# Strassen-like quads: the weight and activation sums move from GpSimd to VectorE, with six rows in flight and another order of products

**Profile.** The page is one execution under the profiler, slowest core; times in us unless marked ns, Lnnn a source line. Parts: engine busy times, 40 slices in busy tenths (PEclk is TensorE's granted clock), DMA queues, the critical chain, the costliest instruction groups (busy, mean ns, idle before and its releaser), DMA issues.

```text
span 1402.1 us, 18614 instructions; the slowest of 8 cores (1384.4 to 1402.1 us)
## 1 busy us (share of the span) xinstructions
PE 1307.3 (93%) x5920; PEld 581.8 (41%) x5920; DVE 952.1 (68%) x1317; ACT 511.3 (36%) x874; POOL 411.1 (29%) x226
## 2 busy tenths in 40 slices
PE   4999999999969999999996999999998799999999
PEld 2444444444424334444442434344443344344444
DVE  5565665618976676787897676688789576767730
ACT  5544444303224444342313444443331344442210
POOL 0111111000527666000072666500007276650000
PEclk9999999999989999999998999999999899999999
DMA  9688878964421221563431222258362212213221
GB/s 239 137 182 176 198 152 172 206 199 106 121 60 61 91 87 64 165 165 123 126 83 62 89 83 69 90 158 186 95 146 59 78 63 89 90 61 107 75 69 59
DMA packets 80016, 162.71 MB, mean 116 GB/s; under 512 B 31664, under 2 KB 34736, under 8 KB 79792
## 3 DMA queue, kind: packets, MB, share of 16 engines
q1 hardware_dynamic: 45216, 130.05, 29.7%
q0 software_dynamic: 9360, 25.17, 11.9%
q10 hardware_dynamic: 25344, 6.29, 2.6%
HBM read 146.81 MB, written 33.55 MB: 129 GB/s over the span
## 4 chain that ended last, share of the span: by engine, by line
PE 64%; DVE 15%; issue 8%; DVEq 7%; ACT 5%; DMA 1%; ACTq 1%; SPq 0%; POOLq 0%
PE ps L406 17%; PE ps_o L489 16%; PE ps L396 12%; PE ps L400 11%; PE ps_o L496 5%; DVE h_act L765 5%; DVEq L732 3%; DVE work L725 3%; PE ps_o L406 3%; DVE work L733 2%; DVE work L762 2%; ACT work L596 2%; DVEq L738 1%; DVE work L723 1%; DVE work L739 1%
## 5 line engine op out<-in xcount | busy, mean ns | idle before, releaser
L489 PE MATMUL ps_o<-wd_bf,h_act 128*128 128x512 bf16 x1536 | 350.0, 385 | 17.7 <-DVE xres L796 17.7
L489 PEld LDWEIGHTS ps_o<-wd_bf,h_act 128*128 128x128 bf16 x1536 | 151.9, 99 | 205.9 <-issue 32.9
L396 PE MATMUL ps<-xn,ring 128*128 128x512 f16 x896 | 220.0, 390 | 4.7 <-DMA ring<-w_gu 4.5
L400 PE MATMUL ps<-xn,ring 128*128 128x512 f16 x896 | 217.7, 387 | 0.0
L596 ACT COPY work<-ps 128x512 f32<-128x512 f32 x216 | 122.9, 587 | 230.6 <-DVE h_act L765 158.7
L762 DVE TENSOR_TENSOR work<-work,ps 128x512 f32<-128x512 f32 x144 | 98.1, 682 | 146.1 <-ACT work L596 129.1
L406 PE MATMUL ps<-x_all,work 128*128 128x512 f16 x576 | 143.8, 395 | 49.8 <-ACT work L596 49.8
L765 DVE SCALAR_TENSOR_TENSOR h_act<-work 128x512 bf16<-128x512 f32 x108 | 158.8, 1471 | 8.5 <-DVE work L762 1.4
L570 ACT ACTIVATE work<-work 128x512 f32<-128x512 f32 x64 | 40.3, 630 | 318.8 <-DVE work L739 318.6
L406 PE MATMUL ps<-x_all,ring 128*128 128x512 f16 x576 | 142.0, 379 | 0.0
L318 POOL TENSOR_TENSOR work<-ring 128x1024 f16<-128x1024 f16 x36 | 77.0, 2138 | 219.7 <-PE ps L406 212.0
(11 more groups left out here) (66 smaller groups left out, 1399.8 us busy)
## 6 DMA issues: line engine op xcount, KB each, us to landing
ring<-gu_bfd SPq DMA_DIRECT2D x72, 512.0 KB, 5.0
ring<-kr_bfd SPq DMA_DIRECT2D x48, 512.0 KB, 4.9
xres<-x_tm SPq DMA_DIRECT2D x64, 256.0 KB, 4.8
out_tm<-xres SPq DMA_DIRECT2D x64, 256.0 KB, 4.4
x_all<-x_tm SPq DMA_DIRECT2D x28, 512.0 KB, 7.4
ring<-w_gu POOLq DMA_DIRECT2D x24, 512.0 KB, 11.4
gu_bfd<-ring SPq DMA_DIRECT2D x24, 512.0 KB, 7.5
ring<-w_kr POOLq DMA_DIRECT2D x8, 512.0 KB, 7.7
```

The costliest lines, as they stand in the source:

```text
L396: ins = te.matmul(bank(kind, idx, 0), w[:, gc * D:(gc + 1) * D], xn[c % 2][:, gc, :], start=(gc == 0), stop=(gc == G - 1))
L400: ins = te.matmul(bank(kind, idx, 1), w[:, C + gc * D:C + (gc + 1) * D], xn[c % 2][:, gc, :], start=(gc == 0), stop=(gc == G - 1))
L489: te.matmul(ps_o[i % 2], h_act[c % 2][:, hg * TC + tt * D:hg * TC + (tt + 1) * D], wd_bf[:, half, hg * 512:(hg + 1) * 512], start=(hg == 0 ...
```

**Timings so far.**

- median of 3 runs: 1390.53 us (1389.43 to 1437.72)
- profiled execution, its time: 1403.69 us
- profiled execution, span of the slowest core (core 1): 1402.1 us
- spans of the cores: 1384.4 to 1402.1 us
- granted TensorE clock, die 0 / die 1: 0.976 / 0.988
- TensorE (PE) busy: 1307.3 us, 93%
- VectorE (DVE) busy: 952.1 us, 68%
- ScalarE (ACT) busy: 511.3 us, 36%
- GpSimd (POOL) busy: 411.1 us, 29%

**Task.**

```python
xn = layernorm(x)                                  # x: (8, 4096, 1024)
# attention: RWKV WKV recurrence over the 4096 steps, v = r
k = einsum('btc,hc->bth', xn, Wk); r = einsum('btc,hc->bth', xn, Wr)
y = wkv_scan(-exp(time_decay), time_first, k, r)   # stable scan with running maximum
attn = einsum('bth,ch->btc', sigmoid(r) * y, Wo)
# feed-forward, int weights times 1/127, hidden 3072
gate = einsum('bsd,hd->bsh', xn, w_gate / 127); up = einsum('bsd,hd->bsh', xn, w_up / 127)
ffn = einsum('bsh,dh->bsd', silu(gate) * up, w_down / 127)
out = x + attn + ffn
```

**Modification.**

- The eight sums for a pair's activations and a quad's weights are issued on VectorE (`x_sums`, `w_sums`) and not on GpSimd. The sums for quad qd+1 stand at the head of quad qd on VectorE; those of a pass's first quad and the activation sums stand in the last three steps of the odd chunk before it.
- Rows of quads go through six buffers: the four of the ring and the first half of the second output buffer `outp[1]`, which is idle in the quads. Semaphores and slots are counted by slot.
- The fourteen products of a quad have another order, with both products on s1 early, and VectorE's and ScalarE's steps follow it.

```diff
--- before.py
+++ after.py
@@ -69,6 +69,20 @@
             RING.append(("q", h0, c0))
             RING_END.append(PPQ * (QP * (c0 // 2 - 1) + h0 // 2 + 1))
 NU = len(RING)
+RING_SLOT = []
+RING_TURN = []
+RING_LAST = []
+for n0, (kind0, row0, c0) in enumerate(RING):
+    if n0 < NS:
+        s0 = n0 % R
+    elif kind0 == "kr":
+        s0 = row0 % R
+    else:
+        s0 = row0 % (R + 2)
+    seen0 = [n1 for n1 in range(n0) if RING_SLOT[n1] == s0]
+    RING_SLOT.append(s0)
+    RING_TURN.append(len([n1 for n1 in seen0 if n1 >= NS]) + 1)
+    RING_LAST.append(seen0[-1] if seen0 else None)
 
 
 def build_nc():
...
@@ -160,7 +174,9 @@
         bank_w = ps_o
 
         def row_w(n):
-            return ring[n % R] if RING[n][0] == "kr" else ring[n % R].bitcast(F16)
+            slot = RING_SLOT[n]
+            w = ring[slot] if slot < R else outp[1][:, (slot - R) * 2048:(slot - R + 1) * 2048]
+            return w if RING[n][0] == "kr" else w.bitcast(F16)
 
         def row_parts(n):
             return row_w(n).rearrange("p (m k j) -> p m k j", m=2, k=2)
@@ -176,7 +192,7 @@
         def loaded(n):
             if n < NS:
                 return sem[f"ldc{n % R}"], 16 * (n // R + 1)
-            return sem[f"ldb{n % R}"], 16 * ((n - NS) // R + 1)
+            return sem[f"ldb{RING_SLOT[n]}"], 16 * RING_TURN[n]
 
         def unit_done(n):
             return sem[{"gu": "t_u", "kr": "t_r", "q": "t_p"}[RING[n][0]]], RING_END[n]
@@ -229,9 +245,12 @@
                     res_load(i)
                 def row_load(n):
                     kind, row, c = RING[n]
-                    sy.wait_ge(*unit_done(n - R))
+                    if RING_SLOT[n] >= R:
+                        sy.wait_ge(sem["t_out"], 8 * c)
+                    if RING_LAST[n] is not None:
+                        sy.wait_ge(*unit_done(RING_LAST[n]))
                     sy.dma_start(out=row_w(n), in_=(kr_bfd if kind == "kr" else gu_bfd)[row]
-                                 ).then_inc(sem[f"ldb{n % R}"], 16)
+                                 ).then_inc(sem[f"ldb{RING_SLOT[n]}"], 16)
 
                 for n in range(NS):
                     kind, row, c = RING[n]
@@ -308,47 +327,6 @@
                     wd_second(k)
                 wo_second()
 
-                def w_sums(qd):
-                    na, nb = RING_AT[("q", qd, 0)], RING_AT[("q", qd, 1)]
-                    a, b = row_parts(na), row_parts(nb)
-                    s1, s2, s4 = w_sum[0], w_sum[1], w_sum[2 + qd % 2]
-                    gp.wait_ge(*loaded(nb))
-                    if qd >= 1:
-                        gp.wait_ge(sem["t_p"], PPQ * (qd - 1) + 6)
-                    gp.tensor_tensor(out=s1, in0=b[:, :, 0, :], in1=b[:, :, 1, :],
-                                     op=Alu.add).then_inc(sem["g_s"], 1)
-                    gp.wait_ge(*loaded(na))
-                    gp.wait_ge(sem["g_s"], 4 * qd + 1)
-                    gp.tensor_tensor(out=s2, in0=s1, in1=a[:, :, 0, :],
-                                     op=Alu.subtract).then_inc(sem["g_s"], 1)
-                    gp.tensor_tensor(out=b[:, :, 0, :], in0=a[:, :, 0, :], in1=b[:, :, 0, :],
-                                     op=Alu.subtract).then_inc(sem["g_s"], 1)
-                    gp.wait_ge(sem["g_s"], 4 * qd + 2)
-                    gp.tensor_tensor(out=s4, in0=a[:, :, 1, :], in1=s2,
-                                     op=Alu.subtract).then_inc(sem["g_s"], 1)
-
-                for p in range(NPR):
-                    c = 2 * p + 2
-                    lo, hi = slice(0, G // 2), slice(G // 2, G)
-                    gp.wait_ge(sem["s_xt"], NT * (c + 2))
-                    flips_landed(gp, c)
-                    flips_landed(gp, c + 1)
-                    if p == 0:
-                        gp.wait_ge(sem["v_h"], 2 * HG)
-                    gp.tensor_tensor(out=x_sum[:, 0], in0=xn[1][:, lo, :], in1=xn[0][:, lo, :],
-                                     op=Alu.subtract).then_inc(sem["g_t"], 1)
-                    gp.wait_ge(sem["g_t"], 4 * p + 1)
-                    gp.tensor_tensor(out=x_sum[:, 1], in0=xn[1][:, hi, :], in1=x_sum[:, 0],
-                                     op=Alu.subtract).then_inc(sem["g_t"], 1)
-                    w_sums(QP * p)
-                    gp.tensor_tensor(out=x_sum[:, 2], in0=xn[1][:, hi, :], in1=xn[1][:, lo, :],
-                                     op=Alu.subtract).then_inc(sem["g_t"], 1)
-                    gp.wait_ge(sem["g_t"], 4 * p + 2)
-                    gp.tensor_tensor(out=x_sum[:, 3], in0=xn[0][:, hi, :], in1=x_sum[:, 1],
-                                     op=Alu.subtract).then_inc(sem["g_t"], 1)
-                    for qd in range(QP * p + 1, QP * (p + 1)):
-                        w_sums(qd)
-
             @blk.tensor
             def _(te):
                 def acquire(kind, idx):
@@ -419,6 +397,8 @@
                     xg, xu = bank_x(qd, 0), bank_x(qd, 1)
                     if k == 0:
                         flips_landed(te, c + 1)
+                        te.wait_ge(sem["v_zA"], G * (c + 1) - 1)
+                    if k == 1:
                         te.wait_ge(sem["v_zA"], G * (c + 1))
                     te.wait_ge(*loaded(na))
                     if qd >= 2:
@@ -428,39 +408,32 @@
                         te.wait_ge(sem["v_hq"], 4 * (qd - 2) + 3)
                     product(xu, a[:, 1, 0, :], b11, True, False)
                     if k == 0:
-                        te.wait_ge(sem["g_t"], 4 * p + 1)
-                    te.wait_ge(sem["g_s"], 4 * qd + 1)
+                        te.wait_ge(sem["v_t"], 4 * p + 4)
+                    te.wait_ge(sem["v_s"], 4 * qd + 1)
                     if qd >= 1:
-                        te.wait_ge(sem["v_cc"], CPQ * (qd - 1) + 4)
+                        te.wait_ge(sem["v_cc"], CPQ * (qd - 1) + 5)
                     product(bank_v[0], s1[:, 0, :], t1, True, False)
-                    if k == 0:
-                        te.wait_ge(sem["g_t"], 4 * p + 2)
-                    te.wait_ge(sem["g_s"], 4 * qd + 2)
+                    if qd >= 1:
+                        te.wait_ge(sem["v_cc"], CPQ * qd)
+                    product(bank_v[1], s1[:, 1, :], t1, True, False)
+                    te.wait_ge(sem["v_s"], 4 * qd + 3)
                     te.wait_ge(sem["s_cp"], CPQ * qd + 1)
                     product(xg, s2[:, 0, :], t2, False, False)
                     te.wait_ge(sem["s_cp"], CPQ * qd + 2)
                     product(xu, s2[:, 1, :], t2, False, False)
-                    if qd >= 1:
-                        te.wait_ge(sem["v_cc"], CPQ * qd)
-                    product(bank_v[1], s1[:, 1, :], t1, True, False)
                     if k == 0:
-                        te.wait_ge(sem["g_t"], 4 * p + 3)
-                    te.wait_ge(sem["g_s"], 4 * qd + 3)
+                        te.wait_ge(sem["v_add"], 8 * c)
+                    product(bank_w[0], a[:, 0, 1, :], b21, True, True)
                     te.wait_ge(sem["s_cp"], CPQ * qd + 3)
                     product(xg, b[:, 0, 0, :], t3, False, False)
                     te.wait_ge(sem["s_cp"], CPQ * qd + 4)
                     product(xu, b[:, 1, 0, :], t3, False, False)
-                    if k == 0:
-                        te.wait_ge(sem["v_add"], 8 * c)
-                    product(bank_w[0], a[:, 0, 1, :], b21, True, True)
-                    if k == 0:
-                        te.wait_ge(sem["g_t"], 4 * p + 4)
+                    product(bank_w[1], a[:, 1, 1, :], b21, True, True)
                     te.wait_ge(sem["s_cp"], CPQ * qd + 5)
                     product(xg, b[:, 0, 1, :], t4, False, True)
-                    te.wait_ge(sem["g_s"], 4 * qd + 4)
-                    te.wait_ge(sem["v_cc"], CPQ * qd + 1)
+                    te.wait_ge(sem["v_s"], 4 * qd + 4)
+                    te.wait_ge(sem["v_cc"], CPQ * qd + 2)
                     product(bank_v[0], s4[:, 0, :], b22, False, True)
-                    product(bank_w[1], a[:, 1, 1, :], b21, True, True)
                     te.wait_ge(sem["s_cp"], CPQ * qd + 6)
                     product(xu, b[:, 1, 1, :], t4, False, True)
                     te.wait_ge(sem["v_cc"], CPQ * qd + 3)
@@ -600,22 +573,22 @@
                                       scale=1.0 / 127.0).then_inc(sem["s_sq"], 1)
 
                     if qd >= 1:
-                        sc.wait_ge(sem["v_hq"], 4 * (qd - 1) + 2)
+                        sc.wait_ge(sem["v_hq"], 4 * (qd - 1) + 1)
                     copied(c1b[0], bank_x(qd, 0), 1)
                     copied(c1b[1], bank_x(qd, 1), 2)
                     if qd >= 1:
                         sc.wait_ge(sem["v_hq"], 4 * qd)
-                    copied(u2b[0], bank_x(qd, 0), 4)
-                    copied(u2b[1], bank_x(qd, 1), 5)
-                    copied(u3b[0], bank_x(qd, 0), 7)
-                    copied(u3b[1], bank_x(qd, 1), 8)
+                    copied(u2b[0], bank_x(qd, 0), 5)
+                    copied(u2b[1], bank_x(qd, 1), 6)
```

(72 more changed lines are left out.)

**Effect.** The kernel after takes 1298.95 us (median of 4 executions, 1298.6 to 1299.09) against 1389.98 us before (median of 4 executions, 1389.28 to 1437.72). One thing in the description of the change has to be put right: the two additional row buffers of 2048 elements take the whole of the second output buffer, not its first half.

A forecast was written before the change was run, and what follows sets the result against it. The prediction took TensorE to set the pace in the quads, kept waiting by late VectorE work. Winning 32 us in quads and 39 us at joins gave 1390.5 - 71 = 1320 us, range 1304 to 1343 us in 8 of 10 cases.

The forecast's parts named there:

- VectorE's stretched instructions: In the quads, VectorE's SBUF-to-SBUF combining instructions average 1471 ns, an addition over the same 128x512 682 ns, while GpSimd's sums run.
- both waits: TensorE's 49.8 us of waits on weight sums in the quads, and its 6.13, 1.32 and 4.93 us at a join.
- a 16-bit sum of 1024 elements: On VectorE in each quad, four such sums were to cost 2.7 us, or 5 us at twice the float32 cost.
- nothing in a quad should wait long: In the quads, sums made a quad ahead and VectorE's work under TensorE's 12.1 us for 56 matmuls should prevent long waits.
- the sum: Over the whole kernel, the gains in quads and at joins were to take 71 us off 1390.5, giving 1320 us.
- The quads: In the quads outside the three first ones, 32 of 35 us of TensorE's waiting were counted as won.
- The joins: At each of three joins, 13 of 16 us of waiting and slow matmuls were counted as won, 39 us in all.

**Why it was faster, and by more than forecast.**

**The main cause.** GpSimd's float16 sums kept VectorE's instructions with two SBUF inputs waiting, and VectorE's lateness made TensorE wait. The direct proof is the kernel after with nothing but the twelve activation sums given back to GpSimd: 1327.5 us against 1299.0. In its trace a scan of VectorE that takes 1.26 us by itself took 5.01 us while one GpSimd sum of 4.97 us ran, and the next two instructions, 0.75 us each by themselves, took 4.32 and 4.54 us. The sums were ready 27 us ahead of the first product that needs them, and TensorE waited for VectorE's residual addition and first weight sum instead. With independent GpSimd additions whose results nobody reads the kernel took 1336.6 us, and TensorE waited 24.3 us for VectorE. With all sums on GpSimd, and everything else as in the kernel after, it took 1360.4 us, 61 us more: the 48 us of the joins before and some 12 us more at the first quads, where with the new order GpSimd starts on its next sums while VectorE is still behind.

Lateness of GpSimd's results is not the cause in the kernel before either. On its core 4 the last activation sum ahead of the three passes ended at 382.8, 722.1 and 1063.6 us, and the first product with activation sums started at 397.95, 739.39 and 1081.26 us, 15 us later or more. In a steady quad, on core 1, the sum for the product at 787.39 us, which had waited 1.09 us, was ready at 781.35. The second of the three joins:

```profile
717.09 4.97 POOL L347 TENSOR_TENSOR x_all<-xn,x_all 128x2048 f16<-128x2048 f16 x1
```

```profile
739.39 1.03 PE L406 MATMUL ps<-x_all,work 128*128 128x512 f16 x4
```

The Trainium skill, page "SBUF — State Buffer", section "Who interferes with whom", says that a VectorE instruction with two SBUF inputs and a GpSimd instruction that reads SBUF take a shared port in turn, and that the second one is blocked until the first is done. The traces agree: the stretched instructions ended shortly behind the end of GpSimd's (0.5 to 1.1 us behind it in the kernel with the twelve sums), and additions with one input in PSUM kept their 682 ns.

**How much lay where.** Between two cores with spans of 1386.6 and 1297.5 us, 48 us were won at the three joins before the passes, 16 us each, and 41 us inside the passes, 1.24 us in each of 33 quads. The two parts answer to different pieces of the change. At the joins only the move off GpSimd helps. Inside a pass either piece closes the gap of 1.09 us: with the sums on GpSimd and the new order of products a quad took 12.09 us; with the sums on VectorE and the old order 12.34; before it was 13.33. That is why the pieces can't be added up. With the weight sums of the second to twelfth quads left on GpSimd the kernel took 1298.9 and 1299.1 us, as with everything moved; so, with the new order, it is the few sums ahead of a pass that had to go. The activation sums among them are worth 28.5 us; no run put only the first weight sums back.

**What the prediction had right.** It named VectorE's stretched instructions as the cause of both waits, allowed a 16-bit sum of 1024 elements the cost of 512 float32 elements or twice that (measured 0.68 us against 0.682, so the lower), and said that nothing in a quad should wait long (1.5 us of waits in the quads of all passes, where there were 49.8 us). It gave the new order of products and the two more rows no price of their own. In part that was luck: inside a pass the new order closes the gap by itself, so the 32 us that it counted there for the move would have come even with the sums on GpSimd.

The Trainium skill, page "VectorE: DVE Perf Modes", section "Mode 2×_1P — pack two bf16 into one 32-bit read", gives two-input instructions on 16-bit data two results in each cycle. The trace agrees: 1024 float16 elements in 0.68 us, 2048 in 1.22 us.

**The step that failed** is the sum: 71 us where 91 came, 1320 us forecast where 1299 was measured and 1304 was the lower bound. Two terms were too small.

- The quads: 32 us were counted, 41 came. The sum took the idle time of the trace, 1.09 us, as the price of a gap, and then a little less. A gap costs more than the idle time shown. A matmul is shown for 0.379 us, but in an unbroken row the next one starts after 0.216; at a gap the idle time is counted only from the end of the 0.379, so 0.16 us are lost besides. The distance from quad to quad, 13.33 us against the 12.1 us that the prediction itself had worked out for 56 matmuls, would have given 1.24 us and 41 us at once.
- The joins: 39 us were counted, 48 came, 16 at each. The prediction had read the 16 us (12.4 of waits and 3.6 of slow matmuls) off the trace of before and kept 3 back for VectorE's new work. VectorE took that work (5 us of activation sums and 2.7 us of first weight sums) without making TensorE wait for more than 0.7 us, because without them it needs 8.4 us for such a step (the distance of its scans while it caught up before, 742.37 and 750.73 us) where TensorE needs 10.4 (48 matmuls at 0.216), and the slack of three steps takes nearly all of them.

Of the 20 us missing, 12 are allowances (3 in the quads, 9 at the joins) for waits that never came, and some 6 are the unseen part of the gaps. The last 2 are the difference between the 91 us of the measured times and the 89 us of the two cores.

**What the other pieces are worth.** The new order is worth 11 us with the sums on VectorE (1310.2 us without it): in the old order a product on s4 came 0.25 us early for the addition behind VectorE's sums, 8 us in 33 quads, and the first quads waited for 2 us more. Six rows instead of four are worth 5 us (1303.9 us without them). With all sums on GpSimd the new order and the six rows together were worth 30 us (1390.0 to 1360.4 us): 41 us won inside the passes and some 12 lost at the first quads.

**Waiting and clock at a join.** At the second join of before, on core 4, TensorE waited for 6.33, 1.21 and 4.94 us. Behind the first wait 24 matmuls took 7.55 us instead of 5.34, behind the third 12 took 4.41 instead of 2.75. That is 12.5 us of waiting and 3.9 of slow matmuls, 16.4 in all, and this join took 16.3 us more than in the kernel after. From 727 to 731 us, right behind the first wait, the granted clock was 0.50, the lower of its two levels (1.2 GHz); from 749 us on it was 1.00 again (2.4 GHz). In the kernel with only the activation sums on GpSimd a wait of 1.92 us left the next 24 matmuls at 5.34 us and the clock at 1.00, and a wait of 5.12 us was followed by a clock of 0.50. In the kernel after, the clock stayed at 1.00. What stays open is what the waits would cost alone: no run had waits of 5 us or more without the lower clock behind them.

**What to carry to other kernels.**

Before giving elementwise work to an idle GpSimd, look at which of VectorE's instructions have both inputs in SBUF, and compare their mean time with the same instruction when GpSimd rests: the cost shows on VectorE's lines, not on GpSimd's. Where VectorE is on the path, a few long GpSimd instructions at the wrong place can cost more (twelve cost 28.5 us) than 132 at a place with slack (nothing). And take what a recurring gap costs from the distance between two rounds, not from the idle time printed at it.

**What the runs showed of the hardware that was not expected.**

- The hold is per instruction. Sums of 2048 elements on GpSimd (5 us) stretched one scan from 1.26 to 5.01 us; additions of 256 elements (889 ns in the trace) raised the mean of VectorE's most stretched weight sum only from 0.68 to 1.16 us. Each short piece does far less harm, but a long row of them adds up: at the first join they ran one behind the other for 45 us ahead of the first product with activation sums, and a join cost some 12.6 us, where the four long sums, 18.4 us in all, cost 9.5.
- GpSimd is held up as well, but little: a sum of 1024 elements took 2.13 us, and 2.56 us where it came while a VectorE instruction between SBUF tensors was running; one of 2048 elements 4.06 and up to 4.98 us.
- Not only instructions with two large inputs are held. Beside a GpSimd sum of 2.56 us VectorE's copy of 128x2 elements took 2.08 us instead of 0.16 (kernel with all sums on GpSimd), and in the kernel before the multiplication of 128x2 elements at L721 took 1.91 us instead of 0.23.
- VectorE with all the sums was busy for less time than without them, 912.4 us against 952.1.
